# Constant products ahead of the early hops, a burst of them at the start, and input rows loaded ahead of contexts, in a five-lane attention and mixture-of-experts kernel

## The chip, the cores and the metric

One core of a Trainium2 chip. The metric is the time of one execution on the device in microseconds (us), as a median of repeated runs.

## The reference

Sixteen sequences of 128 rows and 128 features (`x`), each with a context of 77 rows, go through four layers, each added to its input:

```
x = x + softmax(ln(x) @ ctx.T) @ ctx                                 # A
x = x + moe_attention(ln(x))    # B: top 2 of 4 experts a sequence mix Wq, Wk, Wv; 16 heads of 8
x = x + cross_attention(ln(x), ctx)     # C: rotary embedding, 16 heads of 8
x = x + block(ln(x))            # D: causal attention, y = x + ln(attn), then
                                #    top 2 of 8 experts a row, relu(y @ W1 + b1) @ W2 + b2, ln
```

`ln` is a layer norm over the features. All arrays are float32.

## The kernel before

**Lanes and jobs.** A job is two sequences side by side (256 columns). There are eight jobs. Five lanes (digits 0 to 4) carry them through layers A to D up to the expert weights of D; lanes 0 to 2 take a second job after their first. Lane 5 is the feed-forward part of D for each job in turn ("moe"), and lane 6 ("split") turns W1 into two half-precision parts in eight pieces on ACT (`w1hi`) and DVE (`w1lo`).

**Steps.** A lane is a chain of steps (`way`, line 75). Most are hops: TensorE (PE) writes one PSUM bank, another engine reads it out and releases it. The hops of layers A and B are named `ctxT` (transpose of the contexts), `A.xT` (transpose of the normed rows), `A.s` (scores), `A.pT`, `A.o`, then `B.xT`, `B.hid`, `B.lg` (the gate), and then `B.mix` (mixed weights, line 470), `B.qk` and so on. Attention adds the steps `stack` (L569), `M` (scores for the maxima, L599, reduced on DVE by L1015), `E` (scores again, exponentials on ACT, L790) and `PV` (L613). The moe's products are L671 to L673 and L623.

**What sets the order.** Every engine runs its instructions in the order of one list. The string `ORDER` names, digit by digit, the lane whose next step comes next (712 steps), and `TAKEN` gives the PSUM bank (eight of them) that each step takes. Both are tables written out by an offline planner. Every engine's program is this list with the steps that it has no part in left out, and it waits on semaphores only, so an engine that waits for one lane holds back all that stands behind it.

**A hop on PE** (`hop_step`, line 460) waits first for the lane's previous result to be read (`s_read`), then for its bank (`take_bank`, line 381), and then, by the kind of hop, for `s_ctx`, `s_xn` or the like; then come its matmuls. PE's first instruction also waits for `s_first` (the identity, the first 128 columns of the constants) and `s_init_dve`.

**Loads.** SyncE (SP) issues all of them on one queue (lines 424 to 436): rows and contexts of lane 0, the identity, rows and contexts of lane 1, the gate's constants, rows and contexts of lanes 2 to 4, the other constants, W1 and W2. The first norm (`ln1`, DVE) of a lane waits for its rows (`s_loaded`), its `ctxT` for its contexts (`s_ctx`).

Of the kernel before, what the change touches and what calls it, by code (L numbers as in the profile page):

```python
# [9 lines left out]
F16 = mybir.dt.float16  # L10
# [4 lines left out]
B, T, D, NKC = 16, 128, 128, 77  # L15
NH, HD = 16, 8
E0, E1, FF = 4, 8, 512
LANES = 5
# [50 lines left out]

BANKS, RING, HRING = 8, 8, 4  # L70
STACK_DVE = (1,)
PIECES = UNITS // 2


def way(lane):
# [28 lines left out]


ORDER = (
    "3100042101301324012034130134103320040112014364261224310303066410310032410626642643024310210413130043"
    "1204142044000021422013041020431410321414020114304120320024014021043241001230121040022103123020102431"
    "2201203420301321010203201301201320131021102530541540520155405212502351254025240321150321251015021351"
    "0351025034152343405212010534203052513105215503515021532401205323114020514243310215140250325520351230"  # L110
    "1020512512454015335402511352015051234421125450211352305430105125121200513152401435214402150141022500"
    "1215025410321025031420055525522054525215212550415254252551204521015510454225515502152502550125255121"
    "0515521552105201502051105225515525525251152551515515515155521555525252555252552525555552552555555555"
    "555555555555"
)


TAKEN = (
    "0123456701234567012345670213465702143657021430567214035612740351627405312706534120765130472065173205"
    "6170325641703256412705364120753462071304762130746721534607125340673125067235107623514076213540762354"  # L120
    "0623507623507265307256430725164730425163704251367042513670627501362705143627035164270316742031765402"
    "3176542341765432170561437205361472065347206153470216503427650142376514230751643270146327046325704632"
    "5176042513760453760417536026175430276143027163021675340216753402156740314560371256402751634012736140"
    "2361452036104573261457302615430726143607214356072415607321567013526470315246015372406154370261543025"
    "6174356027435627435605271436052743610527431052371405126372405176254076425703641523760415260341260431"
    "7260473256042713506421352016345015634025613402517364251073642071364520731456240731532407563402756402"
    "7564132567143527064132706453126705341206735142673510247635145760314576201346570123657041237601427360"
    "412760341027634512706435217604321570642315706432175046312705"
)


# [48 lines left out]
def build(nc, x, ctx, pack, rows, half, w1, w2, b2, out):  # L180
    with ExitStack() as stack:
        def sb(name, shape, dt=F32):
            return stack.enter_context(nc.sbuf_tensor(name, shape, dt))

        def sem(name):
            return stack.enter_context(nc.semaphore(name))
# [11 lines left out]
        b2f = sb("b2f", [E1, D])  # L198
        neghalf = sb("neghalf", [128, SPS])
        awake = sb("awake", [128, 1])  # L200

        def P(name, rows_=128):
            a, b = PACK_AT[name]
            return pk[0:rows_, a:b]
# [11 lines left out]
        ctxT = per_lane(sb, "ctxT", [128, SPS * NKC])  # L216
# [69 lines left out]
        bk = [stack.enter_context(nc.psum_tensor(f"bk{i}", [128, 512], F32)) for i in range(BANKS)]  # L286

        s_first, s_gate, s_const, s_w1in, s_moe = sem("s_first"), sem("s_gate"), sem("s_const"), sem("s_w1in"), sem("s_moe")
        s_awake = sem("s_awake")
        s_w1hi, s_w1lo = sem("s_w1hi"), sem("s_w1lo")  # L290
        s_init_dve = sem("s_init_dve")
        s_val = per_lane(sem, "s_val")
# [38 lines left out]
        def after(eng, s, value):  # L331
            if value > 0:
                eng.wait_ge(s, value)

        def turn(items, g, name):
            return g * len(items) + items.index(name) + 1
# [4 lines left out]
        def read(g, name):  # L341
            return turn(READS, g, name)
# [6 lines left out]

        STK_ACT = NT - len(STACK_DVE)  # L350

        def evicted(n):

            return STK_ACT * (n + 1), len(STACK_DVE) * (n + 1)

        def vacated(g, step, slot):

            kind, n = step[0], NUMBER[g, step]
            if kind == "stack":
                if slot in STACK_DVE:  # L360
                    return s_stk_dve, len(STACK_DVE) * n + STACK_DVE.index(slot) + 1
                on_act = [t for t in range(NT) if t not in STACK_DVE]
                return s_stk_act, STK_ACT * n + on_act.index(slot) + 1
# [17 lines left out]
        def take_bank(pe, g, step, slot=0):  # L381

            before = BANK[g, step, slot][1]
            if before is not None:
                pe.wait_ge(*vacated(*before))
            return bank(g, step, slot)
# [23 lines left out]
        @block.sync  # L410
        def _(sp):
            def load_rows(g, s):
                b0 = (g * LANES + s) * SPS
                sp.dma_start(xin[s][:], x[b0:b0 + SPS].rearrange("b t d -> t b d")).then_inc(s_loaded[s], 16)

            def load_context(g, s):
                b0 = (g * LANES + s) * SPS
                sp.dma_start(cin[s][:], ctx[b0:b0 + SPS].rearrange("b t d -> t b d")).then_inc(s_ctx[s], 16)

            def load(g, s):  # L420
                load_rows(g, s)
                load_context(g, s)

            b, c = PACK_AT["wg1"][0], PACK_AT["w0"][0]
            load(0, 0)
            sp.dma_start(pk[:, 0:b], pack[:, 0:b]).then_inc(s_first, 16)
            load(0, 1)
            sp.dma_start(pk[:, b:c], pack[:, b:c]).then_inc(s_gate, 16)
            for s in range(2, LANES):
                load(0, s)  # L430
            sp.dma_start(pk[:, c:], pack[:, c:]).then_inc(s_const, 16)
            sp.dma_start(rw[:], rows.partition_broadcast(128)).then_inc(s_const, 16)
            sp.dma_start(hf[:], half).then_inc(s_const, 16)
            sp.dma_start(w1f[:], w1).then_inc(s_w1in, 16)
            for dst, src in ((w2f, w2), (b2f, b2)):
                sp.dma_start(dst[:], src).then_inc(s_moe, 16)

            for g, st in STEPS:
                kind, s = st[0:2]
                if kind == "hop" and st[2] == "B.xT" and g + 1 < rounds(s):  # L440
                    sp.wait_ge(s_read[s], read(g, "A.o"))
                    sp.sem_inc(s_passed, 1)
                    load_context(g + 1, s)
                elif kind == "hop" and st[2] == "D.cT" and g + 1 < rounds(s):
                    sp.wait_ge(s_base[s], g + 1)
                    sp.sem_inc(s_passed, 1)
                    load_rows(g + 1, s)
                elif kind == "store":
                    sp.wait_ge(s_outb, g + 1)
                    sp.sem_inc(s_passed, 1)  # L450
                    sp.dma_start(out[g * SPS:(g + 1) * SPS].rearrange("b t d -> t b d"), outb[:]
                                 ).then_inc(s_store, 16)
            sp.wait_ge(s_store, 16 * JOBS)

        @block.tensor
        def _(pe):
            mm = pe.matmul
            ident, ident16 = P("ident"), H("ident16")

            def hop_step(g, st):  # L460
                _, s, h = st
                after(pe, s_read[s], read(g, h) - 1)
                o = take_bank(pe, g, st)
                if h == "B.mix":

                    banks = [o] + [take_bank(pe, g, st, i) for i in range(1, SPS)]
# [24 lines left out]
                elif h == "A.o":  # L491
                    for i in range(SPS):
                        last = mm(o[:, i * D:(i + 1) * D], pAT[s][:, i * T:(i + 1) * T], cin[s][:, i, :],
                                  start=True, stop=True)
# [3 lines left out]
                elif h == "C.v":  # L498
                    for i in range(SPS):
                        last = mm(o[0:NKC, i * D:(i + 1) * D], ctxT[s][:, i * NKC:(i + 1) * NKC], P("wv"),  # L500
                                  start=True, stop=True)
# [18 lines left out]
                elif h == "D.v":  # L520
                    for i in range(SPS):
                        last = mm(o[:, i * D:(i + 1) * D], xnT[s][:, i * T:(i + 1) * T], P("dv"),
                                  start=True, stop=True)
# [20 lines left out]
                elif h == "D.lg":  # L544
                    for i in range(SPS):
                        last = mm(o[:, i * E1:(i + 1) * E1], yT[s][:, i * T:(i + 1) * T], P("gate"),
                                  start=True, stop=True)
# [70 lines left out]
            def down(j, k):  # L618
# [5 lines left out]
                              start=c == 0 and i == 0, stop=c == CH - 1, skip_group_check=True)  # L624
                last.then_inc(s_down, 1)

            pe.wait_ge(s_first, 16)
            pe.wait_ge(s_init_dve, LANES)
            for g, st in STEPS:
# [9 lines left out]
                elif kind == "M":  # L639
                    _, s, L, i = st  # L640
# [5 lines left out]
                elif kind == "E":  # L646
                    _, s, L, i = st
# [5 lines left out]
                elif kind == "moe_start":  # L653
                    s = g % LANES
# [4 lines left out]
                    o = take_bank(pe, g, st)  # L659
                    for i in range(SPS):  # L660
                        last = mm(o[:, i * D:(i + 1) * D], combT[s][:, i * T:(i + 1) * T], b2f[:],
                                  start=True, stop=True)
                    last.then_inc(s_accinit, 1)
                    pe.wait_ge(s_y16[s], g // LANES + 1)
                elif kind == "moe":
                    s, n = g % LANES, st[2]
                    o = take_bank(pe, g, st)
# [15 lines left out]
        def _(act):  # L683
# [79 lines left out]
            for g, st in STEPS:  # L763
# [7 lines left out]
                elif kind == "stack":  # L771
                    s, n = st[1], NUMBER[g, st]
                    act.wait_ge(s_spread, n + 1)
                    for t in range(NT):
                        if t not in STACK_DVE:
                            act.activation(qk[s][:, :, t, :], bank(g, st, t)[:].rearrange("p (n w) -> p n w", n=2),  # L776
# [258 lines left out]
        @block.gpsimd  # L1035
        def _(pool):
            pool.memset(neghalf[:], -0.5).then_inc(s_awake, 1)
            links = [0]

            def link(ins):  # L1040
# [30 lines left out]
            for g, st in STEPS:  # L1071
                kind, s = st[0], st[1]
# [15 lines left out]
                elif kind == "hop" and st[2] in ("B.lg", "D.lg"):  # L1088
                    pool.wait_ge(s_read[s], read(g, st[2]))
                    E, n = (E0, "0") if st[2] == "B.lg" else (E1, "1")  # L1090
                    ranks(s, E, P("triL" + n), P("triU" + n)).then_inc(s_rank[s], 1)
                elif kind == "hop" and st[2] == "C.k":
                    pool.wait_ge(s_read[s], read(g, "C.k"))
                    n = SPS * NKC
# [19 lines left out]
                elif kind == "moe_out":  # L1114
                    s = g % LANES
# [93 lines left out]
```

## Time and profile before

| | us |
|---|---|
| median of two runs | 529.52 (528.38 to 530.66) |
| the profiled execution's own time | 522.43 |
| its span, from the first to the last instruction | 520.6 |
| PE busy in the span | 464.4 |
| ACT, DVE, POOL busy | 369.4, 308.7, 159.0 |

The profiled execution was 7.1 us quicker than the median of the two runs. In the profile, PE is the matmul part of TensorE and PEld its weight loads, which run beside it. `x16` behind a shape counts the engine's own instructions: a float32 matmul is two of them. "Granted clock" and PEclk are the share of full speed that TensorE was given.

### The profile page before, as it was taken

The numbers are of one execution on the slowest core, as the hardware profiler recorded it, in microseconds if no ns is written. First come the engines' busy times: TensorE is split into PE (matmuls) and PEld (weight loads), VectorE is DVE, ScalarE is ACT, GpSimd is POOL, SyncE is SP. The second block draws the span as 40 slices with busy tenths as digits, with TensorE's granted clock in tenths as the row PEclk, the third lists the DMA queues.
The fourth block names the chain that finished last, engine by engine and source line by source line (L and its number), as shares of the span: only waits on it lengthen the run. The fifth ranks groups of instructions, "written<-read, shape, count | busy, mean of one in ns | idle before, by whom it ended". The sixth has DMA issues, their size and how long they took to land.

```text
span 520.6 us, 18196 instructions
## 1 busy us (share of the span) xinstructions
PE 464.4 (89%) x7456; PEld 382.6 (73%) x7456; DVE 308.7 (59%) x941; ACT 369.4 (71%) x914; POOL 159.0 (31%) x399
## 2 busy tenths in 40 slices
PE   2876887787779999999999999999999999999793
PEld 2654665565556878788877787888888878989793
DVE  2568989827777847576758767674525662422221
ACT  3668667688777788978779687877776666575452
POOL 3753411313034202545433202250332061242302
PEclk9999799899998999999999999999999999999998
DMA  7900000000000000000000000000000000000000
GB/s 237 380 13 1 1 2 3 3 3 3 3 3 13 3 3 4 3 21 3 13 2 13 3 3 3 3 13 1 4 13 1 3 12 3 2 13 0 11 2 10
DMA packets 6776, 10.75 MB, mean 21 GB/s; under 512 B 464, under 2 KB 6056, under 8 KB 6312
## 3 DMA queue, kind: packets, MB, share of 16 engines
q1 hardware_dynamic: 6696, 9.60, 5.3%
q8 instruction: 60, 0.98, 0.8%
q14 instruction: 20, 0.16, 0.1%
HBM read 8.55 MB, written 1.05 MB: 18 GB/s over the span
## 4 chain that ended last, share of the span: by engine, by line
PE 71%; ACT 12%; DVE 9%; issue 4%; POOL 2%; SPq 1%; DMA 1%; POOLq 0%; DVEq 0%; ACTq 0%
PE bk L623 21%; PE bk L613 7%; ACT w1f L790 6%; PE bk L671 6%; PE bk L672 5%; PE bk L673 5%; PE bk L599 3%; DVE negmax L1015 3%; PE bk L592 2%; PE bk L569 2%; PE bk L532 2%; PE bk L483 2%; PE bk L585 2%; PE bk L470 1%; PE bk L518 1%
## 5 line engine op out<-in xcount | busy, mean ns | idle before, releaser
L623 PE MATMUL bk<-w2f,hT 128*128 128x128 f32 x1024 | 135.6, 276 | 1.6 <-ACT hT L816 1.6
L816 ACT ACTIVATE hT<-bk,pk 128x256 f32<-128x256 f32 x256 | 106.8, 475 | 42.1 <-PE bk L673 41.8
L623 PEld LDWEIGHTS bk<-w2f,hT 128*128 128x128 f32 x1024 | 124.1, 192 | 4.7 <-issue 1.8
L1015 DVE TENSOR_REDUCE negmax<-bk 128x4 f32<-128x512 f32 (+1 forms) x192 | 105.1, 611 | 12.7 <-PE bk L599 12.5
L790 ACT ACTIVATE w1f<-bk 128x512 f32<-128x512 f32 (+1 forms) x192 | 98.5, 601 | 18.1 <-PE bk L599 17.6
L946 DVE SCALAR_TENSOR_TENSOR acc<-bk,comb,acc 128x128 f32<-128x128 f32 x128 | 38.9, 346 | 78.2 <-PE bk L623 77.8
L671 PE MATMUL bk<-yhi,w1hi 128*128 128x256 f16 x256 | 70.2, 274 | 0.1
L673 PE MATMUL bk<-yhi,w1lo 128*128 128x256 f16 x256 | 69.8, 273 | 0.0
L672 PE MATMUL bk<-ylo,w1hi 128*128 128x256 f16 x256 | 69.8, 273 | 0.0
L613 PE MATMUL bk<-w1f,val 128*32 128x128 f32 (+1 forms) x1536 | 52.6, 279 | 4.7 <-ACT w1f L790 4.7
L1048 POOL TENSOR_SCALAR shift<-mv 128x2 f32<-128x2 f32 x40 | 9.8, 246 | 146.7 <-DVE mv L956 145.4
L613 PEld LDWEIGHTS bk<-w1f,val 128*32 128x32 f32 (+1 forms) x1536 | 40.5, 111 | 13.0 <-ACT w1f L790 5.5
L599 PE MATMUL bk<-qk 32*128 32x128 f16 (+2 forms) x1536 | 45.6, 213 | 4.2 <-ACT w1f L790 2.7
L776 ACT ACTIVATE qk<-bk 128x512 f16<-128x512 f32 x72 | 37.9, 604 | 6.5 <-PE bk L569 6.2
L599 PEld LDWEIGHTS bk<-qk 32*128 32x128 f16 (+1 forms) x1536 | 31.8, 97 | 13.5 <-issue 9.1
L1059 POOL TENSOR_TENSOR qkf<-lg 128x16 f32<-128x16 f32 (+1 forms) x32 | 7.5, 254 | 96.6 <-DVE lg L841 67.4
L592 PE MATMUL bk<-hl,hf 32*128 32x128 f16 (+1 forms) x768 | 28.1, 220 | 3.4 <-DVE negmax L1015 0.8
L671 PEld LDWEIGHTS bk<-yhi,w1hi 128*128 128x128 f16 x256 | 25.5, 100 | 7.0 <-issue 1.8
L1050 POOL TENSOR_TENSOR rstd<-ve,neghalf 128x2 f32<-128x2 f32 x40 | 28.4, 711 | 3.3
L592 PEld LDWEIGHTS bk<-hl,hf 32*128 32x128 f16 (+1 forms) x768 | 19.6, 100 | 13.0 <-issue 10.3
L673 PEld LDWEIGHTS bk<-yhi,w1lo 128*128 128x128 f16 x256 | 25.0, 98 | 2.9
L672 PEld LDWEIGHTS bk<-ylo,w1hi 128*128 128x128 f16 x256 | 25.1, 98 | 2.6
(150 smaller groups left out, 780.0 us busy)
## 6 DMA issues: line engine op xcount, KB each, us to landing
w1f<-in_w SPq DMA_DIRECT2D x1, 2048.0 KB, 14.7
w2f<-in_w SPq DMA_DIRECT2D x1, 2048.0 KB
pk<-in_pack SPq DMA_DIRECT2D x1, 1690.0 KB, 8.0
xin<-in_x SPq DMA_DIRECT2D x8, 128.0 KB, 2.6
out<-outb SPq DMA_DIRECT2D x8, 128.0 KB, 1.8
cin<-in_ctx SPq DMA_DIRECT2D x8, 77.0 KB
hf<-in_half SPq DMA_DIRECT2D x1, 416.0 KB, 10.3
rw<-in_rows SPq DMA_DIRECT2D x1, 320.0 KB, 8.8
```

Of the source, the lines that this page charges most:

```text
L592: mm(banks[q][0:nk, t * T:(t + 1) * T], H("two")[rows_, t * T:t * T + nk], mT[s][rows_, i * T:(i + 1) * T], start=L != "D", stop=False)
L599: last = mm(o, qs if q_first else ks, ks if q_first else qs, start=q_first and L != "D", stop=L != "D" or t == NT - 1)
L613: last = mm(o[32 * t:32 * t + 32, (2 * i + a) * T:(2 * i + a + 1) * T], val[s][0:nk, m, SHIFT * r:SHIFT * r + 32], probs[0:nk, ring(n, q), ...
L623: last = mm(o[:, i * D:(i + 1) * D], hT[:, k % HRING, i * T:(i + 1) * T], w2f[:, k, :], start=c == 0 and i == 0, stop=c == CH - 1, skip_gr ...
L671: mm(o[:, m * W:(m + 1) * W], hi, yhi[s][:], start=True, stop=False)
L672: mm(o[:, m * W:(m + 1) * W], hi, ylo[s][:], start=False, stop=False)
L673: last = mm(o[:, m * W:(m + 1) * W], lo, yhi[s][:], start=False, stop=True)
L776: act.activation(qk[s][:, :, t, :], bank(g, st, t)[:].rearrange("p (n w) -> p n w", n=2), ACT.Copy).then_inc(s_stk_act, 1)
L790: act.activation(probs[0:nk, ring(n, q), :], bank(g, st, q)[0:nk, :], ACT.Exp, scale=SCALE[L]).then_inc(s_exp, 1)
L816: act.activation(hT[:, k % HRING, :], bank(g, st)[:, m * W:(m + 1) * W], ACT.Relu, bias=P("b1")[:, k:k + 1]).then_inc(s_relu, 1)
L946: last = dve.scalar_tensor_tensor(out=acc[:, i, :], in0=products(j, e)[:, i * D:(i + 1) * D], scalar=comb[j % LANES][:, i, e:e + 1], in1=a ...
L1015: dve.tensor_reduce(negmax[s][:, i, NT * q:NT * (q + 1)], bank(g, st, q)[:, 0:NT * nk].rearrange("p (t k) -> p t k", t=NT), X_AXIS, ALU.ma ...
```

## The change

1. **A burst.** A tile `filler` (128x256, half precision) is set to 1.0 by POOL right after its first memset. PE waits for that, and then runs 26 products of 256 columns of it into bank 0, before it waits for the identity. No one reads what they write.
2. **One product per early hop.** In the first round of each of the five lanes (`g == 0`), ahead of each of its first eight hops, PE runs one such product into the bank that the hop has just taken: 40 products. For this `take_bank` now stands ahead of the wait for the lane's previous result, in all hops. The hop's own first matmul starts the bank anew.
3. **Loads.** SP issues lane 0's rows, the identity, the rows of lanes 1 to 4, then the contexts of lanes 0 to 4, then the gate's constants and the rest as before.
4. **Order.** `ORDER` and `TAKEN` are new tables. Steps and their counts are the same.

```diff
@@ loads, SP
-            load(0, 0)
+            load_rows(0, 0)
             sp.dma_start(pk[:, 0:b], pack[:, 0:b]).then_inc(s_first, 16)
-            load(0, 1)
+            for s in range(1, LANES):
+                load_rows(0, s)
+            for s in range(LANES):
+                load_context(0, s)
             sp.dma_start(pk[:, b:c], pack[:, b:c]).then_inc(s_gate, 16)
-            for s in range(2, LANES):
-                load(0, s)
             sp.dma_start(pk[:, c:], pack[:, c:]).then_inc(s_const, 16)
@@ hops, PE
+WARMING = 26
+FILLED = ("ctxT", "A.xT", "A.s", "A.pT", "A.o", "B.xT", "B.hid", "B.lg")
+            def fill(o, n):
+                for _ in range(n):
+                    mm(o[:, 0:256], filler[:, 0:128], filler[:], start=True, stop=True)
             def hop_step(g, st):
                 _, s, h = st
+                o = take_bank(pe, g, st)
+                if g == 0 and h in FILLED:
+                    fill(o, 1)
                 after(pe, s_read[s], read(g, h) - 1)
-                o = take_bank(pe, g, st)
@@ start of PE
+            pe.wait_ge(s_filler, 1)
+            fill(bk[0], WARMING)
             pe.wait_ge(s_first, 16)
@@ start of POOL
             pool.memset(neghalf[:], -0.5).then_inc(s_awake, 1)
+            pool.memset(filler[:], 1.0).then_inc(s_filler, 1)
@@ the tables (first line of ORDER)
-    "3100042101301324012034130134103320040112014364261224310303066410310032410626642643024310210413130043"
+    "0000124221101034431024130211020230130420634363162406120140636201402002643134013016231041214300231022"
```

The changed kernel has its lines some nine further down: L486 is `ctxT` there (L477 before), L492 is L483, L495 is L486, L502 is L493, L479 is `B.mix` (L470 before), and L465 is the new product.

On SP, at the start of the program, stood before:

```order
L414 DMA xin<-in_x 128x2x128
L418 DMA cin<-in_ctx 77x2x128
L426 DMA pk<-in_pack 128x128
L414 DMA xin<-in_x 128x2x128
L418 DMA cin<-in_ctx 77x2x128
L428 DMA pk<-in_pack 128x237
```

and now:

```order
L418 DMA xin<-in_x 128x2x128
L427 DMA pk<-in_pack 128x128
L418 DMA xin<-in_x 128x2x128 x4
L422 DMA cin<-in_ctx 77x2x128 x5
L432 DMA pk<-in_pack 128x237
L433 DMA pk<-in_pack 128x3380
```

The first contexts were the second transfer and are the seventh; the last rows were the eleventh and are the sixth.

On PE, at the start of the program (the digit behind a name is the lane, or the bank behind `bk`), stood before:

```order
L477 MATMUL bk0<-pk,cin3 128x77 [waits s_ctx3,s_init_dve,s_first]
L477 MATMUL bk0<-pk,cin3 128x77
L477 MATMUL bk1<-pk,cin1 128x77 [waits s_ctx1]
L477 MATMUL bk1<-pk,cin1 128x77
L477 MATMUL bk2<-pk,cin0 128x77 [waits s_ctx0]
L477 MATMUL bk2<-pk,cin0 128x77
L477 MATMUL bk3<-pk,cin4 128x77 [waits s_ctx4]
```

and now:

```order
L465 MATMUL bk0<-filler 128x256 [waits s_filler]
L465 MATMUL bk0<-filler 128x256 x25
L465 MATMUL bk0<-filler 128x256 [waits s_init_dve,s_first]
L486 MATMUL bk0<-pk,cin0 128x77 [waits s_ctx0]
L486 MATMUL bk0<-pk,cin0 128x77
L465 MATMUL bk1<-filler 128x256
L492 MATMUL bk1<-pk,xn0 128x128 [waits s_xn0,s_read0]
L492 MATMUL bk1<-pk,xn0 128x128
L465 MATMUL bk2<-filler 128x256
L486 MATMUL bk2<-pk,cin1 128x77 [waits s_ctx1]
```

PE's first real product waited for the contexts of lane 3 and now waits for those of lane 0, and lane 0's second hop (`A.xT`) stands second and not sixth.

On PE, around the first `B.mix` (that of lane 0), stood before:

```order
L493 MATMUL bk5<-cin2,rope22 128x128 [waits s_read4,s_read2]
L493 MATMUL bk5<-cin2,rope22 128x128
L483 MATMUL bk7<-pk,xn3 128x128 [waits s_xn3,s_read1,s_read3]
L483 MATMUL bk7<-pk,xn3 128x128
L470 MATMUL bk0<-pk,qk0 32x387 [waits s_read1,s_read2,s_mixT0,s_read0,s_const]
```

and now:

```order
L465 MATMUL bk1<-filler 128x256 [waits s_read2]
L492 MATMUL bk1<-pk,xn1 128x128 [waits s_xn1,s_read1]
L492 MATMUL bk1<-pk,xn1 128x128
L465 MATMUL bk4<-filler 128x256 [waits s_read0]
L502 MATMUL bk4<-cin4,rope24 128x128 [waits s_read4]
L502 MATMUL bk4<-cin4,rope24 128x128
L479 MATMUL bk7<-pk,qk0 32x387 [waits s_read3,s_read0,s_mixT0,s_const]
```

Before, 32 hops stood ahead of this `B.mix`; now 29 hops with 29 constant products do, and three gate and transpose hops of lanes 1 and 3 come behind it.

## Rows read from the trace of the kernel before

**Rows 1.** The page: engines, and slices of 13 us (tenths).

```profile
span 520.6 us, 18196 instructions
PE 464.4 (89%) x7456; PEld 382.6 (73%) x7456; DVE 308.7 (59%) x941; ACT 369.4 (71%) x914; POOL 159.0 (31%) x399
PEclk9999799899998999999999999999999999999998
```

**Rows 2.** Windows: stretch, length, busy us of each engine (instructions), clock, DMA, GB/s.

```profile
8.37:38.07 29.70, 24.20 (x105) 18.11 (x105) 13.96 (x69) 18.70 (x70) 18.06 (x50) 1.00 0.59 228
38.07:101.00 62.93, 48.22 (x890) 34.60 (x894) 56.88 (x141) 43.46 (x103) 18.46 (x48) 0.94 0.01 2
101.00:165.00 64.00, 51.84 (x1164) 37.68 (x1153) 39.40 (x114) 51.64 (x117) 17.38 (x43) 0.96 0.01 3
165.00:516.00 351.00, 340.10 (x5312) 292.15 (x5312) 195.54 (x603) 253.40 (x623) 100.36 (x243) 1.00 0.02 6
```

**Rows 3.** Chain of waits, 0 to 40 us: start, us, what.

```profile
4.80 3.44 DMA cin<-in_ctx
...
8.37 0.50 PE bk L477 x2
...
35.29 2.78 PE bk L470 x16
```

**Rows 4.** The same chain from 8.37 to 38.07 us, by line.

```profile
by line: PE bk L486 16.3%; PE bk L493 11.8%; PE bk L483 10.2%; ACT qk L722 9.8%; PE bk L470 9.4%; ACT xn L755 7.8%; issue 6.2%; PE bk L490 6.2%; PE bk L506 4.7%; DVE nmA L895 4.4%; ACT ctxT L725 2.5%; ACT xnT L731 2.3%; PE bk L503 1.9%; PE 
```

**Rows 5.** Timeline of PE, 34 to 60 us: start, us, engine, line, what.

```profile
34.66 0.63 PE L483 MATMUL bk<-pk,xn 128*128 128x128 f32 x2
35.22 2.81 PE L470 MATMUL bk<-pk,qk 128*32 128x387 f32 x16
38.64 1.16 PE L510 MATMUL bk<-xnT,wc 128*128 128x128 f32 x8
40.07 1.51 PE L470 MATMUL bk<-pk,qk 128*32 128x387 f32 x16
48.82 0.41 PE L483 MATMUL bk<-pk,xn 128*128 128x128 f32 x2 [0.37 <-ACT xn L755]
52.20 2.06 PE L510 MATMUL bk<-xnT,wc 128*128 128x128 f32 x8
```

**Rows 6.** Windows of PE alone, around two falls of the clock.

```profile
50.00:52.00 2.00, 0.71 (x5) 1.00 0.00 0
52.00:54.00 2.00, 2.00 (x11) 0.52 0.00 0
...
96.00:98.00 2.00, 0.71 (x27) 1.00 0.01 4
100.00:102.00 2.00, 2.00 (x51) 0.50 0.00 0
```

**Rows 7.** Timeline of the start, POOL, SP, DVE; a transfer of the page (issue to landing).

```profile
0.72 0.10 POOL L1037 MEMSET neghalf<- 128x2 f32 x1 [0.29 <-POOLq L1202]
0.72 0.43 SPq L414 DMA_DIRECT2D xin<-in_x  x1
7.15 0.49 DVE L953 BATCH_NORM_STATS2 stats<-xin 128x6 f32<-128x128 f32 x2 [1.69 <-DMA xin<-in_x]
...
xin<-in_x SPq DMA_DIRECT2D x8, 128.0 KB, 2.6
```

**Rows 8.** Timeline of PE at 501 us: half-precision products of 256 columns.

```profile
500.90 0.27 PE L672 MATMUL bk<-ylo,w1hi 128*128 128x256 f16 x1
501.01 0.27 PE L673 MATMUL bk<-yhi,w1lo 128*128 128x256 f16 x1
```

More of the change, by code:

```diff
@@ L106 @@
 ORDER = (
-    "3100042101301324012034130134103320040112014364261224310303066410310032410626642643024310210413130043"
[L108 to L113, printed above, removed]
+    "0000124221101034431024130211020230130420634363162406120140636201402002643134013016231041214300231022"
+    "0210310120432304301123020301420120342043242012043131041012423014201013440014103012003410313020112430"
+    "1424140320134203013201340121040322103012302411230302052504532105152450122105413010521502140531251012"
+    "5105545203153102544510324525015153420502213530015541055102321144553235154512435002545154340021530412"
+    "2524315235501243512051231521430524205001450234210251150420311250215202153250215105231512243041023510"
+    "2051555120510250125250150542405102405002524125204521514521205520152105015225115025152110205125512201"
+    "5051555501521525102015225015252555552521515155521551515551525515525552255225525255255555555255555555"
     "555555555555"
@@ L118 @@
 TAKEN = (
[L119 to L128, printed above, removed]
+    "0123456701234567021345760231475602135764021357640213571634025716340257134061254703612450362145073614"
+    "2504723601475263014256703142567043275607435260743126047312046731240675341206735461723054621370652013"
+    "7527015346270315462043156204731250642731054627301546237015243701524637051423760521347650213461502436"
+    "1570624351706423517642315706142537061423174062317062451702634501673146570231465371406731470623417056"
+    "3147205643120351624075316234106527341067354106725416072514367254106730256413075264317502463170456321"
+    "7504362570435620147356124075612472456317245063172406317243016247350124763502174675402617356402315642"
+    "3173564271346271530462715046720146372501437620541762401530761234076154203715432015043167501436752016"
+    "3275014563027451630725146032514607325104362513047625013725614367253167025731064273140562731453627453"
+    "6270143652174062517430251734605147362501736425017326041732614703256147103427560132745630124753604173"
+    "650471365104736250143672015364721056342710563472150643712560"
 )
@@ L200, in build @@
         awake = sb("awake", [128, 1])
+        filler = sb("filler", [128, 256], F16)
         def P(name, rows_=128):
@@ L288, in build @@
         s_first, s_gate, s_const, s_w1in, s_moe = sem("s_first"), sem("s_gate"), sem("s_const"), sem("s_w1in"), sem("s_moe")
-        s_awake = sem("s_awake")
+        s_awake, s_filler = sem("s_awake"), sem("s_filler")
         s_w1hi, s_w1lo = sem("s_w1hi"), sem("s_w1lo")
@@ L418, in load_context @@
                 sp.dma_start(cin[s][:], ctx[b0:b0 + SPS].rearrange("b t d -> t b d")).then_inc(s_ctx[s], 16)
-            def load(g, s):
-                load_rows(g, s)
-                load_context(g, s)
             b, c = PACK_AT["wg1"][0], PACK_AT["w0"][0]
-            load(0, 0)
+            load_rows(0, 0)
             sp.dma_start(pk[:, 0:b], pack[:, 0:b]).then_inc(s_first, 16)
-            load(0, 1)
+            for s in range(1, LANES):
+                load_rows(0, s)
+            for s in range(LANES):
+                load_context(0, s)
             sp.dma_start(pk[:, b:c], pack[:, b:c]).then_inc(s_gate, 16)
-            for s in range(2, LANES):
-                load(0, s)
             sp.dma_start(pk[:, c:], pack[:, c:]).then_inc(s_const, 16)
```

## The prediction

> **What bounds the kernel now.** I read the page first, for the shares of the engines. PE is busy 464 of 520.6 us and no other engine more than 369 [rows 1]. Next the windows, to see where PE's missing 56 us lie [rows 2]. From 165 to 516 us PE is busy 340.1 of 351.0, so that stretch is PE's own work and only a start made earlier can move its end. Ahead of it PE lacks the first 8.37 us, 5.5 of the next 29.7, 14.7 of 62.9, and 12.2 of 64.0. Between 38 and 101 us DVE is the fullest (56.9 of 62.9), and between 101 and 165 ACT and PE share the load (51.6 and 51.8 of 64.0).
>
> Then the chain of waits for the start. PE's first product waits for the contexts of lane 3, issued at 4.80 and there 3.44 us later; at 8.37 it begins [rows 3]. From there to 38.07, the end of lane 0's B.mix, the chain runs 60.5% in PE (L486 16.3, L493 11.8, L483 10.2, L470 9.4, L490 6.2, L506 4.7, L503 1.9), which is 18.0 of 29.7 us [rows 4].
>
> Last the timeline of PE, to see at which clock this is. The same sixteen products of L470 take 2.81 us at 35.22 and 1.51 at 40.07; the two transposes of L483 take 0.63 at 34.66 and 0.41 at 48.82 [rows 5]. L510 takes 1.16 at 38.64, and 2.06 at 52.20, where the window reports a granted clock of 0.52 [rows 5, 6]. So the level of 52 us, 1.2 GHz, is also the level of everything before about 37 us, although the windows print 1.00 there [rows 2]: the profile takes the clock as full until its first recorded fall. PE is busy 24.2 of 29.7 us in that stretch and still runs at the low level. It had risen by 38.64, behind the long products of L470 [rows 5].
>
> **The change part by part.**
>
> *The burst.* POOL's first memset ends at 0.82 us [rows 7]; one of 128x256 behind it I put at 0.3, so PE starts near 1.2. A product of 256 columns in half precision follows the last after 0.11 us at the full clock [rows 8], hence 0.21 at the low one. 26 of them last 2.9 to 5.5 us and end between 4.1 and 6.7. PE otherwise waits till 8.37, so they lie in idle time; they leave PE at 2.4 GHz when the first contexts come, if the clock rises. Price 0, bounds 0 and +0.2 (an end at 6.7 past a landing at 6.5).
>
> The profile shows that PE starts at the low level and that much weaker work than a burst, L470's, ended it. In the Trainium skill, "TensorE: Matmul & The Clock Gate", section on the HAM clock gate, the default is the throttled state and sustained activity releases it. That agrees with these rows. The same section puts the ramp at under 1% of a typical kernel's span and advises against fitting it; by that the whole clock part could be worth 5.2 us at most, against the 7.4 of the sum below. The rows at the two levels decide for me, and the lower figure is near one of the rivals.
>
> *The loads.* Lane 0's contexts are now the seventh transfer. SP issued the first at 0.72 and the tenth by 4.80, 0.45 apart [rows 3, 7], so the seventh goes out at 3.4. Transfers landed 2.6 (median of rows) to 3.44 us (contexts) after issue [rows 3, 7], which gives 6.0 to 6.9. I take 6.5, with the 0.13 until PE's start 6.6. The gain is 8.37 - 6.6 = 1.7 us, bounds 1.2 and 2.1. The rows of lane 3 came to DVE at 7.15 [rows 7] and now come some 2 us sooner, which feeds the norms; nothing waits longer but the contexts of lanes 0 and 1, and lane 0's are what I have just timed. The large constants keep their place in the bytes, so B.mix's wait on them stays far from the path.
>
> *The clock in the first hops.* At full clock the forms shrink to 0.54 (L470), 0.65 (L483) and 0.56 (L510) of their low-clock length [rows 5]; the short ones shrink least, as what they take to drain does not shrink. With 0.59 for the mixture the chain's 18.0 us of PE become 10.6. Gain 7.4 us. Upper bound: 0.54 throughout, 8.3. Lower bound: the rest of the chain, ACT and DVE, takes over. ACT is busy 18.7 us in the stretch [rows 2] and cannot be squeezed below that; 29.7 - 7.4 = 22.3 leaves ACT 84% busy, so it fits, but tightly. If the other engines cap it at 26, the gain is 3.7.
>
> *The constant products.* 29 of the 40 stand ahead of lane 0's B.mix. At 0.11 us they are 3.2 us of PE. PE's own work in the stretch falls to about 24.2 x 0.59 = 14.3, so it is then busy 17.5 of 22 to 23 us, and most of them run where PE waits for ACT. I charge one in five, 0.6 us; bounds 0 and 3.2. The swap of the two waits in a hop costs nothing by itself: PE needed both before it could go on. The other 11 come in the stretch where DVE is fullest: nothing.
>
> *The order.* Of 32 hops ahead of lane 0's B.mix three move behind it. That is work postponed, not saved, and I count 0. The rest of the tables is new too, and no row of before can price it. The nearest rows: the 14.7 and 12.2 us that PE lacks between 38 and 165 [rows 2], and the stretches at the low clock near 52 and 100 us, which came behind windows in which PE was busy 0.71 of 2 us [rows 6]. The mean clock of 0.94 over 62.9 us and of 0.96 over 64.0 [rows 2] is 12.7 us at half clock, 6.3 lost at most. A plan that fills the gaps and avoids these falls gains up to that; one that meets more of them loses about as much. I take 0, since the stages and their loads are the same, and keep -6.3 and +5.
>
> *Sum.* -1.7 - 7.4 + 0.6 = -8.5 us at the end of lane 0's B.mix. Does it reach the end? Each later stage is bound by the load of an engine (DVE, then ACT and PE, then PE alone [rows 2]) and not by a fixed time, so it starts and ends earlier by the same amount. The profiled execution's 522.43 become 513.9. The runs' median is 7.1 us above the profiled time; with the same distance 521.0, which is 1.6% below 529.52.
>
> **The rivals.**
>
> *A. Half of the clock's gain is covered (page's figure).* The shrunken hops uncover ACT, POOL and DVE: their chain of norm, transpose, exponential is serial in each lane, and ACT already does 18.7 us of work in this stretch, POOL 18.1 [rows 2]. Gain 3.7 for the clock, 1.7 for the loads, less 0.6: 4.8, or 524.7. For it: 84% is a high load for an engine that waits on others. Against it: at the low clock it was PE that the chain passed through for 60.5%.
>
> *B. The tables bring more.* A gain of 8.5 plus some 5 of the 6.3 above: 516. For it: 27 us of PE's absence lie between 38 and 165, and the low-clock stretches behind thin windows are avoidable by order [rows 2, 6]. Against it: the stages' fullest engines are at 90% and 81% already.
>
> *C. The clock doesn't rise, or falls back among the hops: slower.* PE was busy 24.2 of 29.7 us in the early hops without a rise [rows 2]. If the burst ends unheard, every constant product costs 0.21 on an engine that has 5.5 us to spare: 29 x 0.21 = 6.1, of which PE's queue takes nearly all, as the idle pieces are single waits. Then 8.37 - 6.8 = 1.6 gained at the start, 6.1 lost, and 11 more at 0.21 add 2.3 less what is idle, say 1: 5.8 slower, 535. The point from which it decides is a clock level in the hops: with more than about half of them at the low one the balance turns. Against it: 26 products without a gap are denser than anything that raised it before, and behind them PE never waits long.
>
> *D. The change doesn't do what it says, the contexts come late.* If bytes and not issue set the landing, lane 0's contexts come at 7 to 7.5 and the start gains 1: 521.7, inside the forecast.
>
> **How the numbers follow.** The forecast with D has 0.45, A 0.18, B 0.29, C 0.08. Differences over 2% (10.6 us, below 518.9 or above 540.1) are about what a measurement of this kernel can tell from no change. Faster by over 2%: all but a little of B, and a tenth of the forecast's upper end, 0.34. Slower by over 2% needs C and a poor table on top: 0.03. The rest, 0.63, is within 2%. The range: from 512 (a gain of 17: the sum at its upper bounds, 1.7 + 8.3, with most of the 6.3 and the spread between runs) to 529 (A with a table that costs 4). It leaves C and the far end of B outside, about 2 in 10.
>
> **What would show it.** Right: 26 products from about 1.2 us on, the last of them 0.11 apart; the first context transpose at 6 to 7 us; four instructions of the A.s hop in 0.6 to 0.7 us and sixteen of B.mix in 1.5; the end of lane 0's first B.mix at 29 to 30 us; PE as full as before in the last 350 us. Wrong: B.mix of lane 0 ends at 33 or later with ACT nearly full ahead of it (A); it ends at 30 but the end has moved by a different amount, which is then the tables' doing (B, or its opposite); products of the hops 0.21 apart (C).

## The result, and the profile after

The changed kernel takes 506.51 us in the median (504.22 to 509.6, 11 runs) beside 525.42 for the kernel before (522.86 to 530.66, 10 runs). The ratio is 0.9641, 95% interval 0.9601 to 0.9681: 3.6% faster, a gain of 18.9 us. The forecast was 521.0 us, 1.6% faster, with a range from 512 to 529. The direction was right and the range missed. Of the 14.5 us between forecast and measurement, 4.1 come from the yardstick: the median of the kernel before was 529.52 from two runs and is 525.42 from ten. The other 10.4 are gain that was not forecast. The median of the kernel before also moved between the rounds below, from 523.66 to 528.77 us, so versions of different rounds are compared by their ratios, each taken to the kernel before as run beside them. Medians are over all runs and ratios over the fast ones alone, which matters twice: one run in twelve of the version with old tables took 880.49 us, and two of the four runs of the slowest hybrid count as slow. The profiled execution took 506.51 us with a span of 504.7, so 15.9 us less span than the profiled one of before.

The page after, the same lines as in [rows 1] (PE's busy time is 2 us less, with 66 matmuls more):

```profile
span 504.7 us, 18310 instructions
PE 462.5 (92%) x7522; PEld 380.4 (75%) x7522; DVE 306.6 (61%) x941; ACT 370.4 (73%) x914; POOL 160.1 (32%) x400
PEclk9977999999998999999999999999999999999898
```

The chain of waits of the changed kernel at its start, which answers to [rows 3]:

```profile
1.12 5.55 PE bk L465 x27
6.67 0.33 PE bk L486 x2
7.08 0.30 ACT ctxT L736
...
26.82 2.78 PE bk L479 x16
```

The first context transpose stands at 6.67 (forecast 6.6), and lane 0's B.mix ends at 26.82 + 2.78 = 29.6 us (forecast 29 to 30, before 38.07). So the gain at this point is the 8.5 us that the prediction summed up. Two views already say that this can't be the forecast's sum alone. The sixteen matmuls took 2.78 us and not 1.5, so this B.mix ran at the low clock. And the window of the early hops shows the clock falling amid them (stretch, length, PE busy, clock, DMA, GB/s):

```profile
20.00:22.00 2.00, 1.88 (x16) 1.00 1.05 451
22.00:24.00 2.00, 1.44 (x7) 0.80 0.96 401
24.00:26.00 2.00, 2.00 (x10) 0.50 0.83 280
...
28.00:30.00 2.00, 2.00 (x16) 0.50 0.07 22
```

The other half of the gain lies behind that point. Three stages, cut at the end of lane 0's B.mix and at the first feed-forward matmul, before and after (columns as in [rows 2]):

```profile
0.00:38.07 38.07, 24.20 (x105) 18.14 (x105) 16.89 (x86) 20.18 (x72) 21.37 (x64) 1.00 0.60 215
38.07:164.12 126.05, 99.17 (x2021) 71.48 (x2021) 95.73 (x252) 94.94 (x218) 35.84 (x91) 0.95 0.01 2
164.12:520.60 356.48, 340.98 (x5332) 292.95 (x5332) 196.09 (x605) 254.29 (x624) 101.81 (x245) 0.99 0.02 6
```

```profile
0.00:29.60 29.60, 23.63 (x152) 16.55 (x153) 15.68 (x75) 19.26 (x67) 20.64 (x58) 0.89 0.78 277
29.60:151.77 122.17, 99.84 (x2177) 72.00 (x2177) 99.28 (x275) 99.62 (x233) 37.35 (x98) 0.97 0.01 3
151.77:504.70 352.93, 339.02 (x5196) 291.84 (x5194) 191.68 (x592) 251.49 (x614) 102.11 (x246) 0.99 0.02 6
```

The gain is 8.5 us by the first cut, 3.9 in the middle stage and 3.5 in the last. The middle stage is shorter and does more: ACT 99.6 us of work where it did 94.9, DVE 99.3 where it did 95.7, in less time. The last stage is left with 5196 matmuls where it had 5332. These are moved steps, which only the new order can give.

### The profile page after: what moved, and what is told of

Its sections match the earlier page's. It is cut to its first block, busy times and chain, and to the rows that moved or that the text cites. A ratio compares the mean times of both kernels' runs of the same rounds, so it can differ in the third digit from the quotient of the medians.

```text
span 504.7 us, 18310 instructions
## 1 busy us (share of the span) xinstructions
PE 462.5 (92%) x7522; PEld 380.4 (75%) x7522; DVE 306.6 (61%) x941; ACT 370.4 (73%) x914; POOL 160.1 (32%) x400
## 4 chain that ended last, share of the span: by engine, by line
PE 72%; DVE 11%; ACT 7%; POOL 6%; issue 4%; POOLq 0%; DVEq 0%; ACTq 0%
PE bk L632 22%; PE bk L622 7%; PE bk L682 6%; PE bk L684 5%; PE bk L683 5%; DVE negmax L1026 4%; PE bk L608 3%; ACT w1f L801 3%; PE bk L601 2%; PE bk L479 2%; PE bk L578 2%; PE bk L465 2%; PE bk L541 2%; PE bk L594 1%; PE bk L492 1%
## 5 line engine op out<-in xcount | busy, mean ns | idle before, releaser
L622 PE MATMUL bk<-w1f,val 128*32 128x128 f32 (+1 forms) x1536 | 51.3, 275 | 2.0 <-ACT w1f L801 1.7
```

What stands on the lines that cost most here:

```text
L622: last = mm(o[32 * t:32 * t + 32, (2 * i + a) * T:(2 * i + a + 1) * T], val[s][0:nk, m, SHIFT * r:SHIFT * r + 32], probs[0:nk, ring(n, q), ...
```

## The experiments

**First round: which part of the change.** Theory 1 was the prediction's, corrected for the result: products 7, loads 2, tables the rest. Theory 2: the tables make nearly all. Theory 3: the products make nearly all.

*Without any constant product* (new loads, new tables; here and below a diff shows the lines that count, and `...` lines left out):

```diff
-                if g == 0 and h in FILLED:
-                    fill(o, 1)
-            fill(bk[0], WARMING)
```

> New loads and new tables, but none of the 66 constant products. If the clock of the early hops is worth the 7 us that the prediction gave it (theory 1: products 7, loads 2, tables the rest of the 19), this takes 513 to 514 us, and lane 0's first B.mix, which ended at 29.6 us with the products, ends at 35 to 37 with its sixteen matmuls in 2.8 us. If the tables made nearly all of the gain and the products little (theory 2), 507 to 509. If the products made nearly all of it (theory 3), 520 or more.

508.77 us, ratio to before 0.9706 (0.9656 to 0.9756). Theory 2. Lane 0's B.mix began at 29.05 and not at 33 or later, though it and all hops ahead of it ran at the low clock:

```profile
20.53 0.64 PE L490 MATMUL bk<-pk,xn 128*128 128x128 f32 x2
27.63 0.64 PE L490 MATMUL bk<-pk,xn 128*128 128x128 f32 x2
29.05 2.81 PE L477 MATMUL bk<-pk,qk 128*32 128x387 f32 x16
```

(L490 is the transpose of L483 before, L477 is B.mix.) The low-clock level is the 0.63 of [rows 5], and still the point came 6 us sooner than before.

*Old tables, all else new:*

```diff
-    "0000124221101034431024130211020230130420634363162406120140636201402002643134013016231041214300231022"
+    "3100042101301324012034130134103320040112014364261224310303066410310032410626642643024310210413130043"
...
```

> Burst, products per hop and new loads, with the tables of before. Theory 1: 525.4 less 7 for the clock and about 0.5 for the loads (the old table begins with lane 3's contexts, now the tenth transfer), 517 to 518. Theory 2: 523 to 525. Theory 3: 507 to 510.

525.10 us, ratio 1.0019 (0.9989 to 1.0049): no gain at all. Its stages:

```profile
0.00:35.60 35.60, 28.27 (x163) 19.94 (x164) 17.75 (x88) 20.23 (x72) 21.92 (x66) 0.82 0.64 230
35.60:166.53 130.93, 102.77 (x2029) 73.88 (x2029) 94.88 (x250) 94.73 (x218) 35.44 (x90) 0.90 0.01 2
166.53:523.10 356.57, 341.10 (x5332) 292.96 (x5332) 196.02 (x605) 254.51 (x625) 101.79 (x245) 0.99 0.02 6
```

It is no pure test of the prediction's sum, for two reasons. The old order begins with the contexts of lane 3, now the tenth transfer, so the loads can't bring their 1.7 us here: the first context transpose stood at 7.83 for 8.37. And the clock did not hold. It fell near 13 us and again near 26, and the sixteen matmuls of B.mix took 2.81 us (windows of PE alone):

```profile
12.00:14.00 2.00, 1.48 (x9) 0.69 0.93 227
14.00:16.00 2.00, 2.00 (x11) 0.50 1.10 408
28.00:30.00 2.00, 1.74 (x8) 0.50 0.02 7
```

So the old order was never seen with all its early hops at the full clock. Products and loads bring 2.5 us to the end of B.mix (35.60 for 38.07), and the next stage takes 4.9 more (130.93 for 126.05), at a mean clock of 0.90 where it was 0.95. The lead is lost in one stage, next to a lower clock there. That the lower clock is what took it was only argued: I did not change the clock alone in that stage.

*Burst only:*

```diff
-                if g == 0 and h in FILLED:
-                    fill(o, 1)
```

> The changed kernel with the burst of 26 but without the product ahead of each early hop. If the burst alone sets the clock and the hops hold it (their clock fell at 23 us even with the products), this is at 506 to 508. If the products per hop are what holds it, the clock falls soon after 10 us and most of the 7 us are lost: 511 to 513.

509.06 us, 0.9687 (0.9640 to 0.9733), lane 0's B.mix at 28.81. The burst by itself changes nothing that can be seen beside the version without products. Its trace says why: the full clock that the burst brought was gone near 11 us, and the hops up to about 30 us ran at the low one.

```profile
12.00:14.00 2.00, 2.00 (x12) 0.50 0.89 313
```

The figure lies between the two forecasts, so it does not separate them well.

*Tables only:* the kernel before with the new ORDER and TAKEN and nothing else.

```diff
-    "3100042101301324012034130134103320040112014364261224310303066410310032410626642643024310210413130043"
+    "0000124221101034431024130211020230130420634363162406120140636201402002643134013016231041214300231022"
...
```

> The kernel before with the new tables alone: old loads, no products. Theory 1: 525.4 less about 10, 515 to 516, and some 2 us above the version without products but with the new loads. Theory 2: 508 to 511. Theory 3: 523 or more.

507.82 us, 0.9707 (0.9647 to 0.9767), just under the 508 to 511 of theory 2. Two tables of digits make some 16 of the 19 us.

**Second round: order or banks, and which piece of the order.** For mixed orders a table of banks has to be made anew, so the first two runs are controls with banks by a plain rule. The diffs of this round give the rule by which the tables were made; the kernels hold the tables written out. The first has the new ORDER, the second the old.

```diff
-TAKEN = (
+TAKEN = banks_by_age(ORDER)   # the free bank released longest ago
...
```

> A control: the kernel before with the new ORDER and with banks given by a plain rule (the bank released longest ago), not by the new TAKEN. If the tables' gain lies in the order of the steps, this stays near the 507.8 us of the version with both new tables (507 to 510). If it lies in the choice of banks, it loses much of the 16 us (515 or more).

518.24 us, 0.9836 (0.9751 to 0.9920). That is on the side that was to speak for the banks, and the next run takes this reading back.

> A control: the kernel before with its own ORDER and banks by the same plain rule. If banks matter little, 523 to 527; if the old TAKEN was what held it back, below 518.

533.45 us, 1.0142 (1.0061 to 1.0224), outside both forecasts. The plain rule costs both orders about as much (1.4 points of the ratio for the old, 1.3 for the new), so the old table of banks was not what held the kernel back, and with equal rules the new order is ahead by 3.1 points. Each table of banks seems to be worth some 7 us all the same. For the old order that is clear of the interval; for the new one it is not, as its two versions ran in different rounds and their intervals just touch (0.9647 to 0.9767, 0.9751 to 0.9920).

```diff
+ORDER = steps_of(new)[:85] + [s for s in steps_of(old) if s not in the first 85]
```

> The kernel before with the first 85 steps in the new order (up to the first E; 81 of these 85 steps are the old list's first 85 too) and all others in the old order, banks by the plain rule. If the 7 us that the new tables gain up to lane 0's first B.mix carry through to the end, 515 to 518. If an early lead is lost again whatever makes it, as it was when constant products gave it, 522 to 525, and the later order makes the gain. If the early order makes all of it, 507 to 510.

537.57 us, 1.0214 (1.0144 to 1.0283): no faster than the old order throughout, and probably slower (the intervals overlap), although lane 0's B.mix began at 29.27 in it and at 34.76 in the other. None of the three forecasts had that. The lead of 5.5 us at B.mix is lost whole, and the mean clock from 38 to 101 us was 0.71. The same stretch, first in this version, then in the new order throughout with the same rule for banks:

```profile
38.00:101.00 63.00, 49.67 (x695) 34.16 (x695) 46.22 (x121) 34.58 (x82) 16.10 (x43) 0.71 0.01 1
38.00:101.00 63.00, 49.79 (x987) 34.89 (x986) 53.24 (x140) 44.93 (x105) 16.73 (x45) 0.91 0.01 2
```

PE was busy for the same time in both and ran 695 matmuls in one and 987 in the other.

```diff
+ORDER = steps_of(old)[:85] + [s for s in steps_of(new) if s not in the first 85]
```

> The counterpart: first 85 steps in the old order, all others in the new one. Lead carries: 514 to 517. Lead is lost anyway, later order makes the gain: 507 to 510. Early order makes all: 522 to 525.

528.35 us, 1.0030 (0.9989 to 1.0071), against 1.0142 for the old order: it gains 1.1 of the 3.1 points, with intervals that just touch. It too lay outside all three forecasts.

> The kernel before with the first 249 steps in the new order (to just ahead of the first feed-forward step) and the rest in the old, banks by the plain rule. With that rule the old order takes 533 and the new 518. If the order ahead of the feed-forward part makes the 15 us, 518 to 521. If the order behind it makes them, 531 or more.

The same cut at step 249, just ahead of the feed-forward part: 523.28 us, 0.9970 (0.9944 to 0.9997), so 1.7 of the 3.1 points, between its two forecasts.

> The counterpart: first 249 steps in the old order, the rest in the new, banks by the plain rule. Gain ahead of the feed-forward part: 530 to 534. Gain behind it: 518 to 521. If the parts only pay together, as cuts at step 85 showed, both this and its counterpart stay near 530.

547.24 us, 1.0356 (1.0246 to 1.0466): 2.1 points worse than the old order, which no forecast had. So the pieces do not add up. Cut at 85, they come to -0.4 points (+0.7 and -1.1), and cut at 249 to +0.4 (-1.7 and +2.1, taken across two rounds), where the whole has -3.1. The 15 us of difference belong to the order as a whole.

What in it makes them stays open. One thing goes roughly along with the time in the six versions of this round: the mean granted clock from 38 to 101 us is 0.91 and 0.92 in the two quickest (new order; new up to 249), 0.89 with the old first 85 steps, 0.84 in the old order, and 0.78 and 0.71 in the two slowest. A badly fitting order may leave PE thin stretches behind which the clock falls, as in [rows 6], and so cost twice. No run here parts the waiting from the clock. With the searched tables of banks a lower clock in this stretch is not the difference: it was 0.94 before and 0.93 with the tables alone.

**Third round: more products, and the loads.**

```diff
-                    fill(o, 1)
+                    fill(o, 2)
```

> The changed kernel with two constant products ahead of each early hop in place of one. In its trace the clock fell at 23 us, in the midst of the early hops, for 7 us. If more work there holds it, and the clock of the early hops is worth something, lane 0's first B.mix runs at the full clock (1.5 us) and the time falls by 1 to 3 us to 504 or 505. If the early hops aren't held back by PE any more, the clock rises and the time stays at 506 to 508, and the 40 more products of 0.11 us cost up to 2.

507.49 us, 0.9668 (0.9584 to 0.9752), with lane 0's B.mix in 1.51 us at 26.20. The clock held through B.mix, and the time stayed where it was within what four runs can show.

```diff
-            for s in range(1, LANES):
-                load_rows(0, s)
-            for s in range(LANES):
-                load_context(0, s)
+            load_context(0, 0)   # and so on: rows, contexts of each lane in turn
```

> The changed kernel with the loads in their old order. The prediction gave the new order of loads 1.7 us, as the contexts of lane 0 came first at 8.37; but with the new tables alone PE's first product started at 4.1 us, since it now waits for the second transfer. If the loads are worth nothing with the new tables, 506 to 507, if they are worth the 1.7, 508 or more. With the burst in the way the start is at 6.6 in both, which speaks for the first.

504.48 us, 0.9630 (0.9569 to 0.9691): the new order of loads is worth nothing that can be seen.

**Fourth round: sizes, side by side on one chip.**

> The changed kernel again, as the yardstick for the three beside it: 504 to 507 us.

505.87 us, 0.9635 (0.9596 to 0.9675).

> The new tables alone, beside the changed kernel. If products and loads together are worth what the ends of the traces say, 0 to 2 us, it takes 1 to 2 us more than the changed kernel; if the clock of the early hops is worth the 7.4 us of the prediction, 512 or more.

508.18 us, 0.9688 (0.9647 to 0.9730), a little past the 1 to 2 us that were expected above the changed kernel.

> The changed kernel with the old order of loads, beside it. Loads worth nothing: within 1 us of the changed kernel. It was at 504.5 when it ran first, so it may be 1 to 2 us faster.

505.25 us, 0.9626 (0.9591 to 0.9661).

```diff
-            fill(bk[0], WARMING)
```

> The changed kernel with the 40 products per hop but without the burst. In the prediction's account the burst alone brings the clock up and the rest only holds it, so this would be as slow as no products or slower, since products at the low clock cost 0.21 us each: 2 to 5 us above the changed kernel. If PE isn't what the early hops wait for, within 1 us of the changed kernel.

505.97 us, 0.9644 (0.9604 to 0.9684).

So beside the tables alone, all else together is worth 2.3 us (508.18 - 505.87), and the loads and the burst nothing that intervals of 0.4% can show; what there is comes, by what is left, with the 40 products ahead of the hops. The two intervals of the ratios overlap; the version without products in the first round, 2.3 us above the changed kernel's first median, points the same way. Here the clock was high in all early hops of the changed kernel and low in those of the tables alone, which gives the cleanest comparison, of one execution each. First the changed kernel, then the tables alone, by stage:

```profile
0.00:26.80 26.80, 20.62 (x152) 15.23 (x153) 13.61 (x67) 18.67 (x67) 18.21 (x53) 1.00 0.84 305
26.80:149.52 122.72, 99.75 (x2178) 71.82 (x2177) 100.97 (x284) 99.77 (x234) 40.05 (x103) 0.97 0.01 3
149.52:502.00 352.48, 338.85 (x5196) 291.56 (x5194) 191.61 (x592) 251.32 (x614) 101.77 (x246) 0.98 0.02 6
```

```profile
0.00:31.60 31.60, 21.37 (x97) 16.66 (x97) 15.71 (x75) 20.07 (x67) 20.30 (x57) 1.00 0.69 259
31.60:154.12 122.52, 100.95 (x2170) 72.72 (x2166) 99.54 (x275) 99.68 (x233) 37.09 (x98) 0.96 0.01 3
154.12:504.80 350.68, 336.31 (x5196) 290.18 (x5194) 191.56 (x592) 251.20 (x614) 101.78 (x246) 0.99 0.02 6
```

At the beginning of B.mix the full clock is 3.5 us ahead (25.29 for 28.82), at its end 4.8 (1.3 of them B.mix itself). In the other profiled execution of the tables alone B.mix began at 27.86, so these figures hold to about 1 us. At the end of the span 2.8 are left. Of the 2.0 between, 1.8 are in the last stage, with equal matmuls in both. There the clock fell just as the feed-forward part began (windows of PE in the changed kernel):

```profile
146.00:150.00 4.00, 2.43 (x56) 1.00 0.02 4
150.00:154.00 4.00, 4.00 (x35) 0.58 0.11 33
```

In the execution of the tables alone the same thin stretch (PE busy 2.47 of 4 us from 150 to 154) was not followed by a fall.

## Why the prediction was wrong, point by point

**The clock in the first hops (7.4 us forecast).** This step failed in its size. The rows at two levels were read rightly: everything up to 37 us was at 1.2 GHz. The error was in what followed. I took the chain's 60.5% in PE [rows 4] as PE's own slowness and scaled it. Within the old order it was also a queue. Lane 0's mixing weights were ready at 31.4 us in the kernel before, and PE came to B.mix at 35.22, behind five other hops. In the version with the tables alone, at the same low clock, they were ready at 27.2 and PE came at 28.82. So of the 6.4 us by which B.mix began sooner, 2.2 were queue right ahead of it, and 4.2 lie in the hops before the weights were ready. First the kernel before, then the tables alone:

```profile
30.87 0.51 DVE L867 TENSOR_SCALAR qk<-pk,gsel,lmax 128x32 f32<-128x32 f32 x2
31.51 1.22 PE L493 MATMUL bk<-cin,rope 77*128 77x128 f32 x4 [0.76 <-ACT rope L733]
32.52 0.63 PE L490 MATMUL bk<-pk,qk 128*77 128x128 f32 x2
...
34.66 0.63 PE L483 MATMUL bk<-pk,xn 128*128 128x128 f32 x2
```

```profile
26.71 0.51 DVE L867 TENSOR_SCALAR qk<-pk,gsel,lmax 128x32 f32<-128x32 f32 x2
27.41 0.64 PE L483 MATMUL bk<-pk,xn 128*128 128x128 f32 x2
27.83 1.06 PE L493 MATMUL bk<-cin,rope 77*128 77x128 f32 x4
28.82 2.81 PE L470 MATMUL bk<-pk,qk 128*32 128x387 f32 x16
```

The full clock with its products and the new loads measured 4.8 us at the end of B.mix, above my lower bound of 3.7, and 2.3 in the medians. With the old tables the clock was high in only part of the early hops; products and loads measured 2.5 there and nothing in the end. What the full clock throughout is worth in the old order was not measured. The forecast also took it as held: in the first profiled execution of the changed kernel it fell at 23 us, which its rival C named. The Trainium skill, "TensorE: Matmul & The Clock Gate", section on the HAM clock gate, puts the cost of the ramp at under 1% of a typical span. The measured 2.3 of 508.2 us is 0.5%, so it agrees, as far as overlapping intervals allow. I had set it aside for a sum over rows that was not a sum over waits.

**The order (0 forecast, -6.3 to +5).** This step failed by the most: a term was put at 0 because no row priced it. The tables alone are worth 15.8 us of span (520.6 to 504.8): 6.5 up to the end of B.mix, 3.5 in the middle, 5.8 in the last stage. I had counted "work postponed, not saved" for the three hops that moved behind B.mix and had not asked the same of the rest. My bound was taken from the low-clock stretches, and the clock was not where it came from: its mean in the middle stage went from 0.95 to 0.96. The bound that would have held is PE's absence ahead of the feed-forward part, about 40 us by the windows; I had those 26.9 us behind B.mix in the windows and priced only the clock in them. Rival B named a gain from the tables, with 0.29, too small a price, and the clock's 7.4 still in its sum.

**The loads (1.7 forecast).** The contexts landed a little sooner than forecast: without products PE began on them at 6.34 (forecast 6.6). In the changed kernel PE began at 6.63 because the burst had just ended, and not because it waited for them. The gain is 0 as far as can be seen. With the new tables PE's first real product needs lane 0's contexts and the identity, the second and third transfers of the old loads, and began at 4.07 without any change to the loads. The wait of 8.37 us was one of the old order, which put lane 3 first. With the new loads and no products it began later and not sooner:

```profile
4.07 0.52 PE L477 MATMUL bk<-pk,cin 77*128 77x77 f32 x2 [4.07 <-DMA pk<-in_pack]
6.34 0.49 PE L484 MATMUL bk<-pk,cin 77*128 77x77 f32 x2 [6.34 <-DMA cin<-in_ctx]
```

Yet B.mix began at 28.82 in the first and at 29.05 in the second. So 2.3 us at PE's first product were worth 0.2 at B.mix, and the step that took a start made earlier as gained in full failed too.

**The constant products (0.6 forecast as a cost).** Not separable from the clock; two per hop instead of one changed nothing that four runs can show (507.49), which fits the argument that they are nearly free.

**"A lead is kept to the end."** This step failed. The lead of 2.5 us with the old tables was gone one stage later, one of 5.5 us was gone when the old order followed the new beginning, and of the 4.8 us of the full clock 2.8 were left. The share of a stage's fullest engine was 81 to 90%, so the stages were not bound by one engine's work alone; that the rest is where the lead is lost was argued and not shown.

**Why the total at B.mix was right.** 1.7 + 7.4 - 0.6 met the 8.5 us exactly, by luck. The tables alone brought 6.5 of them, a term that stood at 0, and the clock in that execution at most the other 2.0. In the second profiled execution of the same kernel, where the clock held, B.mix ended at 26.80 and the gain there was 11.3. The prediction had named a sign for this case, B.mix near 30 us and an end moved by another amount, and had read it as the tables' doing; that sign came, and the reading was right.

## What to carry to other kernels

Where every engine runs a fixed list, a wait on the chain has two readings, a slow engine and a badly placed step; look up when the input was ready and what the engine ran from then on, before scaling its time by a clock. When a change brings a new schedule with it, price the schedule first, by all the idle time of the engine that bounds the end, and do not put it at zero because its rows can't be read. A forecast that meets a milestone is no proof of its terms: take the parts away one at a time.

## What the runs showed of the hardware

- The 27 products at the start, the burst and the first hop's, took 5.55 us together. The first 24 began some 0.21 us apart, the level of 1.2 GHz; the last three, from 6.17 on, 0.11 apart. So the clock rose just before the burst's end and was at 2.4 behind it (L486, L492 in 0.35 and 0.41 us).
- The same program showed different clocks in its early hops in two profiled executions: one fell at 23 us and ran B.mix in 2.81 us, the other held and took 1.51. Without the burst but with the products per hop the clock rose as well, between two transposes at 16.53 (0.63 us) and 20.71 (0.41 us).
- Without any constant product the early hops stayed low although PE was busy 2.00 of 2 us in several windows, up to about 32.9 us: the transposes at 32.24 still took 0.67.
- The choice of PSUM banks alone, at the same old order of steps, was worth 1.4% (0.6 to 2.2). In the new order it measured 1.3%, not clear of the intervals.
